# Attention head of a fused transformer block: scores of blocks two and three ahead of the turns, the last low probabilities ahead of the low query

## What was changed

In a step without `out`, for query blocks two and three (`i` of 1 and 2), PE computes the scores before it turns the probabilities of the same block, ACT takes the exponential before pt_hi, and DVE takes the maximum before pt_lo. For blocks one and four the order stays. On DVE the low query part qc_lo, which was the last operation of `query_rope`, becomes a function of its own, and comes behind the last pt_lo of a step instead of ahead of it; in steps with `out` and ahead of the first head it stays where it was. The operations themselves are the same.

```diff
@@ scalar: step
+                    score_first = i in (1, 2)
+                    if score_first and not tail:
+                        exps(b, k, j % 2, i)
                     if not first:
                         probs_high(b, k - 1, i)
-                    if not tail:
+                    if not score_first and not tail:
                         exps(b, k, j % 2, i)
@@ tensor: step
+                    score_first = i in (1, 2)
+                    if score_first and not tail:
+                        score(b, k, j % 2, i, first)
                     if not first:
                         turn_probs(b, k - 1, (j - 1) % 2, i, after_out=(j == 1 and i == 0))
-                    if not tail:
+                    if not score_first and not tail:
                         score(b, k, j % 2, i, first)
@@ vector: end of query_rope
                 nc.vector.tensor_copy(qr_hi[:, par, :], qr_full[:, :]).then_inc(qr_hi_ready, 1)
+
+            def query_low(b, k, par):
+                n = at_head(b, k)
                 dve.wait_ge(qc_hi_ready, n + 1)
                 low(qc_lo[:, par, :], ps[:, QC, :], qc_hi[:, par, :], qc_lo_ready)
@@ vector: step, out
                     query_rope(b, k + 1, (j + 1) % 2)
+                    query_low(b, k + 1, (j + 1) % 2)
                     probs_low(b, k - 1, 2)
@@ vector: step
                 for i in range(0 if out else TT):
                     if i == TT - 1 and not last:
                         query_rope(b, k + 1, (j + 1) % 2)
+                    score_first = i in (1, 2)
+                    if score_first and not tail:
+                        maxima(b, k, j % 2, i)
                     if not first:
                         probs_low(b, k - 1, i)
-                    if not tail:
+                    if i == TT - 1 and not last:
+                        query_low(b, k + 1, (j + 1) % 2)
+                    if not score_first and not tail:
                         maxima(b, k, j % 2, i)
-                        if i > 0:
-                            normalize(b, k, j % 2, i - 1)
+                    if i > 0 and not tail:
+                        normalize(b, k, j % 2, i - 1)
                 if not tail:
                     normalize(b, k, j % 2, TT - 1)
@@ vector: ahead of the first head
                 query_rope(b, 0, 0)
+                query_low(b, 0, 0)
                 steps(dve, b, step)
```

## What the kernel has to compute

```python
scores = jnp.einsum('bqhd,bkhd->bhqk', q, k) * scale
scores = jnp.where(causal_mask[None, None], -jnp.inf, scores)
attn = jax.nn.softmax(scores, axis=-1)
out = jnp.einsum('bhqk,bkhd->bqhd', attn, v).reshape(b, l, NH * HD)
return out @ wo
```

## The kernel as it stood

| what | value |
|---|---|
| median of 3 runs | 2291.27 us (2289.49 to 2291.36) |
| profiled execution, its own time | 2289.07 us |
| its span in the profile | 2287.2 us |
| granted TensorE clock, mean | 0.925 of full |
| PE busy | 1951.1 us (85%) |
| DVE busy | 1147.5 us (50%) |
| ACT busy | 607.2 us (27%) |
| POOL busy | 693.7 us (30%) |
| exponentials (L657, ACT) x256 | 135.3 us, mean 528 ns |
| low parts of turned probabilities (L906, DVE) x256 | 123.4 us, mean 487 ns |
| row maxima (L928, DVE) x256 | 124.0 us, mean 484 ns |
| turns (L755, PE matmul) x640 | 109.9 us, idle before 43.0 us, of it 38.6 us ended by ctx_lo |

### Profiler output for the unedited kernel

The page is one execution under the profiler, slowest core; times in us unless marked ns, Lnnn a source line. Parts: engine busy times, 40 slices in busy tenths (PEclk is TensorE's granted clock), DMA queues, the critical chain, the costliest instruction groups (busy, mean ns, idle before and its releaser), DMA issues. The chain is left out here.

```text
span 2287.2 us, 33429 instructions
## 1 busy us (share of the span) xinstructions
PE 1951.1 (85%) x10164; PEld 1633.4 (71%) x10165; DVE 1147.5 (50%) x2620; ACT 607.2 (27%) x1444; POOL 693.7 (30%) x685
## 2 busy tenths in 40 slices
PE   6679996799968999689985999999799999999910
PEld 4357775677756777577774788888699999999900
DVE  3646665466655666456664654443422222222247
ACT  1223332333323333133331111111122322322300
POOL 1231122111131111312113125540544555550066
PEclk8889997899979999699996999999899999999955
DMA  8540012511034001431013414420444444422277
GB/s 264 194 127 28 28 39 79 155 31 32 33 105 135 29 28 39 138 96 35 28 35 135 186 56 147 152 101 5 152 155 154 151 159 154 148 83 73 76 233 238
DMA packets 128661, 242.37 MB, mean 106 GB/s; under 512 B 12377, under 2 KB 55385, under 8 KB 125870
## 3 DMA queue, kind: packets, MB, share of 16 engines
q1 hardware_dynamic: 106568, 163.40, 21.6%
q0 software_dynamic: 13296, 68.17, 8.4%
q10 hardware_dynamic: 8698, 9.51, 1.4%
HBM read 155.29 MB, written 85.75 MB: 105 GB/s over the span
## 5 line engine op out<-in xcount | busy, mean ns | idle before, releaser
L657 ACT ACTIVATE probs<-ps_attn,nmx 128x128 f32<-128x128 f32 (+3 forms) x256 | 135.3, 528 | 462.2 <-DVE nmx L930 460.9
L592 POOL TENSOR_TENSOR qr_lo<-qr_full,qr_hi 128x512 fp32r<-128x512 f32 x64 | 82.3, 1286 | 485.4 <-DVE qr_hi L915 485.4
L64 PE MATMUL ps_routed<-wt_hi,h_tile_hi 128*128 x632 | 211.8, 335 | 10.5 <-DVE h_tile_lo L1723 4.9
L66 PE MATMUL ps_routed<-wt_hi,h_tile_lo 128*128 x632 | 204.7, 324 | 0.0
L65 PE MATMUL ps_routed<-wt_lo,h_tile_hi 128*128 x632 | 204.6, 324 | 0.0
L906 DVE TENSOR_TENSOR pt_lo<-ps_attn,pt_hi 128x128 fp32r<-128x128 f32 (+3 forms) x256 | 123.4, 487 | 84.0 <-ACT pt_hi L651 83.9
L608 POOL TENSOR_TENSOR xt<-xt,gated 128x512 f32<-128x512 f32 x64 | 82.3, 1286 | 262.7 <-DVE gated L989 262.7
L1629 POOL TENSOR_TENSOR wt_lo<-raw,wt_hi 128x704 fp32r<-128x704 f32 (+1 forms) x105 | 156.4, 1521 | 0.0
L1730 DVE TENSOR_TENSOR act<-silu,ps_routed 128x352 f32<-128x352 f32 x79 | 41.3, 522 | 221.7 <-PE ps_routed L66 221.7
L64 PE MATMUL ps_shared<-h_hi,gu_hi 128*128 128x512 f32 x352 | 137.9, 392 | 11.6 <-POOL gu_lo L1206 11.6
L755 PE MATMUL ps_attn<-ident,probs 128*128 128x128 f32 x640 | 109.9, 277 | 43.0 <-DVE ctx_lo L906 38.6
(11 more groups left out here) (255 smaller groups left out, 5218.0 us busy)
## 6 DMA issues: line engine op xcount, KB each, us to landing
raw<-in_w_exp POOLq DMA_DIRECT2D x14, 2176.0 KB, 9.3
head_w_in<-scratch_head_w SPq DMA_DIRECT2D x64, 384.0 KB, 3.0
scratch_xs<-zeros SPq DMA_DIRECT2D x4, 5120.0 KB, 24.3
rows_in<-scratch_xs SPq DMA_DIRECT2D x80, 256.0 KB, 2.6
scratch_y<-y SPq DMA_DIRECT2D x79, 256.0 KB, 2.0
wmod<-in_wmod ACTq DMA_DIRECT2D x6, 1024.0 KB, 7.9
scratch_head_w<-head_w SPq DMA_DIRECT2D x16, 384.0 KB, 2.6
xn<-in_x SPq DMA_DIRECT2D x5, 1024.0 KB, 6.2
```

Of the source, the lines that this page charges most:

```text
L64: nc.tensor.matmul(out, w_hi, x_hi, start=start, stop=False)
L66: return nc.tensor.matmul(out, w_lo, x_hi, start=False, stop=stop)
L592: nc.gpsimd.tensor_tensor(qr_lo[:, par, :], qr_full[:, :], r32(qr_hi[:, par, :]), ALU.subtract).then_inc(qr_lo_ready, 1)
L657: nc.scalar.activation(probs[:, par, i, 0:(i + 1) * P], ps[:, S0 + i, 0:(i + 1) * P], ACT.Exp, bias=nmx[:, par, i:i + 1], scale=SCALE, acc ...
```

## Measured

Change in run time: +0.33%.

| | before | after |
|---|---|---|
| median | 2289.49 us (2286.87 to 2292.28, 9 runs) | 2295.08 us (2291.87 to 2301.88, 9 runs) |
| ratio, 95% interval | | 1.0033 (1.0022 to 1.0045) |
| span of the profiled execution | 2287.2 us | 2293.3 us |
| granted TensorE clock, mean | 0.925 | 0.924 |

What follows compares the result with a forecast made beforehand. A chain over PE, ACT and DVE was taken to pace the heads. Plus 2.2 us over 44 heads, minus 0.8 us without a next query and plus 2.6 us with statistics: plus 4 us, 2295 us, range 2285 to 2303 us.

Steps and rivals of the forecast that it cites:

- What bounds the heads: A chain over PE, ACT and DVE paces heads, one every 10.9 us; PE's saved 0.9 us returns before the context.
- The gain from the later low query part: On DVE the last pt_lo no longer stands behind qc_lo: minus 0.60 us a head.
- The cost of the block order: On DVE, pt_lo of blocks two and three comes after its block's maximum and exponential: plus 0.65 us a head.
- The net of an ordinary head: Gain and cost on the chain together: plus 0.05 us a head, about 2.2 us over 44 heads.
- The steps near a batch's end: Four heads with statistics before ctx_lo: plus 2.6 us; four heads without a next query: minus 0.8 us.

## Review

### Why the prediction was right

The main cause: the change removed 0.59 us from the chain that paces a head and put 0.64 us into it, so next to nothing came of either. What it put in comes from ACT, which takes the exponentials of blocks two and three ahead of pt_hi, the high parts of the turned probabilities. With the whole change but ACT's order left as before, the kernel took 2240.82 us instead of 2295.08 us, and an ordinary head (one in a step without the output projection, away from a batch's ends) 9.92 us instead of 10.93 us. The 36 ordinary heads make 1.7 us of the 6.1 us by which the profiled execution grew; the remainder is a sum of larger terms of both signs, named below, most of which were not foreseen.

- **What bounds the heads.** Said: not PE, but a chain over PE, ACT and DVE from one head's context to the next one's; PE's stops are slack. Right. With PE's order alone changed, its stop of 0.56 us at the turn of block two went, a stop of 0.88 us stood before the context, the head stayed at 10.88 us and the time at 2290.01 us against 2288.8 us. The Trainium skill (Trainium Architecture — The Big Picture, Inside one NeuronCore) says that each engine has its own instruction stream and that the streams meet only in semaphores; the trace agrees, as a wait moved about in PE's stream with no time gained or lost in a head.
- **The gain from the later low query part, in the chain of the changed kernel.** Said: minus 0.60 us a head, and the last maximum, which comes later for it, is hidden. Right: with the block order changed and the low query part left where it was, the head took 11.52 us; with both, 10.93 us, so 0.59 us. The wait of 0.59 us that DVE had ahead of ctx_lo took up the later maximum and is gone. The gain depends on what else stands there: by itself, in the kernel before, the same move gave 0.22 us a head (10.88 to 10.66 us, 2277.38 us), because the last pt_lo then waited 0.28 us for its pt_hi. In the changed kernel the whole chain is later than ACT's last pt_hi, and the move counts in full.
- **The cost of the block order.** Said: DVE would wait 0.90 and 1.11 us ahead of the second and third pt_lo, instead of 0.80 and 0.62 us, and 0.65 us a head would be added. Right: the waits are 0.91 and 1.12 us, and the order alone took the head from 10.88 to 11.52 us, plus 0.64 us. Each pt_lo stood behind the pt_hi of its block, which before was made while DVE took a maximum or a division; now the maximum and the exponential of the same block come first, one engine waiting for the other.
- **The net of an ordinary head.** Said: plus 0.05 us. Measured 0.05 us (1.7 us over 36 of them). The forecast counted 44: it took the first and the fourth changed head of each batch for ordinary, and they were not.
- **The steps near a batch's end.** Said: plus 2.6 us where the statistics stand between the last maximum and ctx_lo, minus 0.8 us in the steps without a next query, 1.8 us together. Measured in the interval that holds both, 0.36 us in each batch: 1.4 us. The two parts can be told apart: with the block order alone this interval took 0.2 us less than before (11.0 instead of 11.2 us), and with the later low query part alone 0.58 us more (11.8 us), where 0.2 and 0.65 us were forecast.
- **What was not foreseen.** The forecast had no term for PE's clock, and with it a longer stop of PE has a price. In the first head of each batch PE's stop ahead of the context grew from 1.0 to 1.7 us; in three of the four batches the granted clock then fell from 1.00 to 0.50 for about 3.5 us, and the head took 1.4 to 1.6 us more. In the remaining batch the stop was the same, the clock stayed at 1.00 and the head took 0.05 us more. Together that is 4.6 us where 0.2 us was forecast. The other kernels fit: with the block order alone the stop was 2.3 us and the clock fell in all four batches, with PE's order alone it was 1.7 us and the clock fell in two, and in the kernels with stops of 1.0 us or less (before, the later low query part alone, the change with ACT's order of before) in none. Two more things add 2.7 us. The fourth changed head of each batch grew by 0.40 us instead of 0.05 us. In it DVE stood for 0.30 us ahead of the maximum of block two with nothing to wait for, in all four batches:

```profile
477.67 0.42 DVE L937 TENSOR_REDUCE mx<-ps_attn 128x1 f32<-128x256 f32 x1 [0.30 <-issue]
```

  Before, the instruction at that place was a pt_lo, for which DVE waited 0.80 us for ACT anyway (196.69 us in the first batch), and no such stop is to be seen there. The stop is in both other kernels in which DVE takes the maxima first, and costs nothing in the one where PE is busy throughout (9.92 us). The Trainium skill (Runtime: NRT & Kernel Launch, Instruction fetch mechanics) says that a sequencer refills its instructions in blocks of 256 while it runs, at a cost that is mostly hidden; whether this stop is such a refill no run here shows. And the last step of a batch, whose order was not changed, took 0.20, 0.46, 0.72 and -0.03 us more. In it PE stops for 2.5 us, before and after, and the granted clock falls from 1.00 to 0.50. Before the change it fell 5.3 us into the step in three batches (9.98 us) and 2.0 us into it in the fourth (10.71 us); after it, between 2.5 and 3.7 us into it (10.18 to 10.70 us). Why it falls at another moment was not tried and stays open.

So the mechanism of the ordinary head was right in both of its terms, and the agreement of the time, 2295.08 us against 2295 us forecast, is in part luck. In the trace the stretches with changed steps and the last steps gave 11.5 us where 4 us were forecast, and stretches in which no order was changed took 5.4 us back. The median rose by 5.6 us from 2289.49 us, while the forecast of 2295 us started from 2291.27 us. The forecast left "slower" and "no change" nearly even (0.38 and 0.41); what came is slower, clear of the noise but small, 0.33% with an interval of 0.22% to 0.45%.

### What to carry to other kernels

An idle stop of the busiest engine says where work could be put, not that the time falls: follow the chain through the engines first, and look for the wait that paces the loop. Where two engines hand work back and forth (maximum, exponential, high part, low part), interleave two independent strands on the one that answers, so that the copy that another engine waits for goes ahead of an operation that itself waits; here the same reordering was worth minus 48.0 us against the kernel before with two calls on ACT left in place, and plus 5.6 us with them moved. A gain and a cost that cancel should be timed apart: the two parts of this change were plus 42.9 us and minus 11.4 us by themselves, and plus 5.6 us together, so parts on one chain don't add up. And where a stop of the matrix engine grows, look at the granted clock behind it, in the odd steps at a batch's ends too: a sum of waits has no term for it.

### What the runs showed of the hardware

With the block order alone, a stop of PE of 1.90 us, after steps with stops of 1.5 us, was followed by a stretch at a granted clock of 0.64 (part at 2.4 GHz, part at 1.2 GHz), in which a matmul of 384 columns took 0.52 us instead of 0.34 us; in the changed kernel stops of 0.93 us, and one of 1.29 us in the same step of the batch, left the clock at 1.00. The length of a stop doesn't settle it. Ahead of the first context of the changed kernel's batches the stops were 1.72 to 1.76 us; the clock fell behind three of them, and not behind the one of 1.74 us. With PE's order alone there were four stops of 2.42 us; the clock fell at two and stayed at 1.00 at the other two. The kernel before has two stops of 1.7 us in one step of each batch, and its clock stayed at 1.00. The Trainium skill (TensorE: Matmul & The Clock Gate, What's actually happening) says that the low clock is the default and that activity lifts it; the row agrees, in that the clock fell behind an idle stop. DVE can stand for 0.30 us at an instruction for which the profile shows no wait, at the same place in each of four batches and in each of the three kernels with DVE's maxima of blocks two and three first.
